# Cross-attention on raw token turns, with part of the preparation moved into the wave and the walk back

## The edit

Slot embeddings: the load is issued behind the context; the squares and the root run on ScalarE during the wave, the scales on VectorE at the first step of the walk back, and their transposes on TensorE in the walk back. The first ten distance rows are formed inside the context stage, and the wave's first step runs ahead of the last store. Cross-attention: the first-half weights are centred (multiplied by I - 1/D) and scaled by the gate in the walk back, and means and biases are formed there too. Raw token tiles are turned instead of normalised ones, three of them before the last tile's second layer and one after it; the factor 1/std is applied when the product is added. The last tile's copies around `w2` are cut in halves, one of them on ScalarE. Before the experts, three tiles are normalised on ScalarE, the fourth on VectorE.

```diff
-    DSPANS = [(0, 1), (1, DG)] + [(n, n + DG) for n in range(DG, STEPS, DG)]
+    DSPANS = [(n, n + DG) for n in range(0, STEPS, DG)]
+    EARLY = 2
+    EARLY_AT = 7
+    SLOTS_AT = 7
+    EARLY_T = 3
-        squares = region_x[:, 3536:3536 + 4 * TC * D].rearrange(...)
+        squares = region_x[:, 0:4 * TC * D].rearrange(...)
-    SIGN_LAG, EXIT_LAG, WEIGH_LAG = 4, 5, 6
+    SIGN_LAG, EXIT_LAG, WEIGH_LAG = 3, 4, 5
...
 SP: for u in range(UN): ... context loads ...
-                if u == 5:
-                    sp.dma_start(se_n[:, :, :], ...)
+            sp.dma_start(se_n[:, :, :], ...)
...
 ACT, context stage: for u in range(UN + 1):
-                if u == 8:   # 4 squares, root
-                if u == 11:  # 4 scaled copies of se_n
+                if u == EARLY_AT + 2:
+                    distances(0, 7)
+                if u == UN:
+                    distances(1, 7)
...
 ACT, wave: for n in range(WEIGH_LAG + NSP):
+                if n == SLOTS_AT:
+                    # 4 squares, root
+            # behind the loop: 4 scaled copies of se_n, se_t, the gates' tanh
+            act.wait_ge(means_ps, 1)
+            a.activation(wc_t[:, 0, :], bank(3)[:, 0:D], ACT.Copy, scale=tgx[:, 1:2]).then_inc(means_up, 1)
+            act.wait_ge(means_ps, 1 + B)
+            a.activation(means_s[...], bank(4), ACT.Copy, scale=tgx[:, 1:2]).then_inc(means_up, 1)
...
 ACT, tail
-            for n in (3, 4):
-                for h in range(2):
-                    roots(n, h)
-                    tokens_out(n, 2 * h)
-                    tokens_out(n, 2 * h + 1)
+            roots(3, 0, EARLY_T)
+            tiles_out(3, RAW_BANK, 0, EARLY_T)
+            act.wait_ge(y_ps, TT + 1)
+            a.activation(y_t[:, Q // 2:Q, (TT - 1) * P:TT * P], bank(Y_BANKS[1])[...], ACT.Copy).then_inc(y_side, 1)
+            tiles_out(3, RAW_BANK, EARLY_T, TT)
+            roots(3, EARLY_T, TT)
+            def normalised(t):
+                act.wait_ge(shift_up, t // 2 + 1)
+                a.activation(xn_s[:, t, :], x_s[:, t, :], ACT.Identity, scale=fac[:, t:t + 1],
+                             bias=shift[:, t:t + 1]).then_inc(xn_up, 1)
+            roots(4, 0, 2)
+            normalised(0)
+            normalised(1)
+            tiles_out(4, PAIR_BANKS[0], 0, 2)
+            roots(4, 2, 4)
+            normalised(2)
+            tiles_out(4, PAIR_BANKS[1], 2, 4)
...
 PE, context stage
+            def step_rows(n, at):
+                s0, s1 = DSPANS[n]
+                pe.wait_ge(prod_up, min(2 * UN, 2 * PAIRS * (n + 1)))
+                for s in range(s0, s1):
+                    last = T.transpose(bank(at)[:, (s - s0) * N:(s - s0 + 1) * N], prod[0:N, :, s], ident[0:N, 0:N])
+                last.then_inc(dist_ps, 1)
+                if u == EARLY_AT:
+                    step_rows(0, 7)
+                if u == UN + 1:
+                    pe.wait_ge(relu_up, 1)
+                    step_rows(1, 7)
...
 PE, walk back
+            slots_by_feature()
+            T.matmul(bank(3)[:, 0:D], center[:, :], wc_t[:, 0, :], start=True, stop=True).then_inc(means_ps, 1)
+            # for each batch: 3 matmuls of csum_g with wc_t[:, 1], 1 of the bias, into bank 4
...
 PE, tail
-            mean_and_bias(1)
+            for t in range(EARLY_T):
+                tokens_turned(t)          # transposes x_s, waits f0_used
             by_hidden(TT - 1)
-            mean_and_bias(0)
-            transpose_tokens(3, 0)
-            transpose_tokens(3, 1)
-            second_layer(TT - 1)
             token_part(0)
             token_part(1)
-            mean_and_bias(2)
-            mean_and_bias(3)
-            keep_warm(NORM_WARM[1], 0)
-            transpose_tokens(3, 2)
-            transpose_tokens(3, 3)
-            keep_warm(NORM_WARM[1], 0)
+            second_layer(TT - 1)
             token_part(2)
-            token_part(3)
-            keep_warm(NORM_WARM[2], 0)
+            keep_warm(NORM_WARM[1], 4)
+            tokens_turned(EARLY_T)
+            keep_warm(NORM_WARM[1], 4)
+            token_part(EARLY_T)
+            keep_warm(NORM_WARM[2], 4)     # 4 in place of 2
...
 DVE, context stage and walk back
             for u in range(UN + 2):
                 if u >= 2:
                     store_products(u - 2)
                 if u < UN:
                     add_squares(u)
-                if u == 10:
-                    slot_scales()
+                if u == UN:
+                    dve.wait_ge(prod_ps, UN)
+                    wave_step(0)
+            v.tensor_copy(move_w[:, :, 0:1], ...)      # stood ahead of the stage before
+            for s in range(1, STEPS):
+                wave_step(s)
+            # walk back, first step: slot_scales()
...
 DVE, tail; for t in 0, 1, 2: as before, then
+                variances(t, t + 1)
+                with_means(t)             # xn_s = x_s + means_s
+            v.tensor_copy(z_s[:, 0:half], bank(SUM_BANKS[t % 2])[:, 0:half]).then_inc(z_up, 1)
+            v.tensor_copy(z_s[:, half:HID], bank(SUM_BANKS[t % 2])[:, half:HID]).then_inc(z_up, 1)
+            factors(3, 0, 0, EARLY_T)
+            v.tensor_copy(y_t[:, 0:Q // 2, t * P:(t + 1) * P], bank(2)[...]).then_inc(y_up, 1)
+            add_attended(0)               # x_s = product * fac + xn_s
+            add_attended(1)
-            add_soft(TT - 1)
-            variances(1)
-            add_attended(0)
-            normalise(3, 1)
-            variances(0)
-            normalise(4, 0)
-            add_attended(1)
-            variances(1)
-            normalise(4, 1)
+            add_soft(t)
+            variances(t, t + 1)
+            variances(0, 2)
+            add_attended(2)
+            with_means(t)
+            factors(3, 1, EARLY_T, TT)
+            add_attended(t)
+            factors(4, 0, 0, 2)
+            shifts(0)
+            variances(2, 4)
+            factors(4, 1, 2, 4)
+            shifts(1)
+            normalise(t, xn_last)
```

More of the change, by code:

```diff
@@ L63, in gated_stack @@
     DG = 5
-    DSPANS = [(0, 1), (1, DG)] + [(n, n + DG) for n in range(DG, STEPS, DG)]
+    DSPANS = [(n, n + DG) for n in range(0, STEPS, DG)]
+    EARLY = 2
+    EARLY_AT = 7
+    assert DG * EARLY <= 2 * TC and DG <= TC
     ND = len(DSPANS)
@@ L75, in gated_stack @@
     WARM_AT = 8
-    KEYS_WARM, MASK_WARM, NORM_WARM = 20, 7, (1, 2, 2)
+    KEYS_WARM, MASK_WARM, NORM_WARM = 20, 7, (1, 2, 4)
     TAIL_C = 4
-    XT_BANKS = {2: (5, 6, 7, 0), 3: (0, 1, 2, 3), 4: (4, 5, 6, 7)}
+    XT_BANKS = {2: (5, 6, 7, 0)}
+    RAW_BANK = 5
+    XA_BANKS = (6, 6, 2, 0)
+    PAIR_BANKS = (7, 5)
+    Y_BANKS = (2, 0)
+    EARLY_T = 3
     H_BANKS = (5, 6, 7, 0)
@@ L171, in gated_stack @@
         csum_g = sb("csum_g", [P, B, THIRDS])
-        csum = sb("csum", [P, B])
-        csum_b = sb("csum_b", [P, B, SP])
+        means_s = sb("means_s", [P, TT, D])
+        center = sb("center", [P, P])
+        shift = sb("shift", [P, TT])
         gx_b = sb("gx_b", [P, 2])
@@ L264, in gated_stack @@
         exp_ps = sem("exp_ps")
-        csum_up = sem("csum_up")
+        means_ps = sem("means_ps")
+        means_up = sem("means_up")
+        shift_up = sem("shift_up")
+        xn_last = sem("xn_last")
+        y_side = sem("y_side")
         tg_up = sem("tg_up")
@@ L482, in _, with roots @@
             a = nc.scalar
-            def roots(n, h):
-                pair = slice(2 * h, 2 * h + 2)
-                act.wait_ge(var_up, 4 * (n - 1) + 2 * h + 2)
+            def roots(n, t0, t1):
+                tiles = slice(t0, t1)
+                act.wait_ge(var_up, 4 * (n - 1) + t1)
                 if n == 2:
-                    a.activation(vr[:, 0, pair], mv[:, pair, 1], ACT.Sqrt)
-                a.activation(vr[:, 1, pair], mv[:, pair, 1], ACT.Sqrt, bias=eps[:, 0:1]).then_inc(root_up, 1)
+                    a.activation(vr[:, 0, tiles], mv[:, tiles, 1], ACT.Sqrt)
+                a.activation(vr[:, 1, tiles], mv[:, tiles, 1], ACT.Sqrt, bias=eps[:, 0:1]).then_inc(root_up, 1)
             def tokens_out(n, t, scale=1.0):
@@ L496, in tokens_out, with tiles_out @@
                              scale=scale).then_inc(xt_up, 1)
+            def tiles_out(n, at, t0, t1):
+                act.wait_ge(xt_ps, TT * (n - 1) + t1)
+                a.activation(xt_s[:, t0 * P:t1 * P], bank(at)[:, t0 * P:t1 * P], ACT.Copy).then_inc(xt_up, t1 - t0)
             act.wait_ge(consts, 4)
@@ L525, in rows_out, with distances @@
                              bias=bb_n[:, q:q + 1]).then_inc(rows_up, 1)
+            def distances(n, at):
+                act.wait_ge(dist_ps, n + 1)
+                s0, s1 = DSPANS[n]
+                rows = cost[:, 1 + s0:1 + s1, 1:R]
+                a.activation(rows, spread(at, s1 - s0), ACT.Relu).then_inc(relu_up, 1)
+                act.wait_ge(relu_up, n + 1)
+                a.activation(rows, rows, ACT.Sqrt).then_inc(dist_up, 1)
             for u in range(UN + 1):
@@ L535, in _ @@
                     rows_out(u - 1)
-                if u == 8:
```

(233 more changed lines are left out.)

28 lines of the change are left out of this document (13 added, 15 removed).

## The program it belongs to

```python
x = x + tanh(g_xattn[0]) * align(ctx, ln(x))       # DTW: distances, wave of path costs, walk back, sum by path
x = x + tanh(g_ffn[0])   * soft_mixture(ln(x))     # slots, dispatch, combine; 512 slots, w1, w2
x = x + tanh(g_xattn[1]) * (ln(x) @ W[:, :128].T + mean(ctx, axis=1) @ W[:, 128:].T + b)
x = x + tanh(g_ffn[1])   * top2_experts(ln(x))     # 8 experts, 128 -> 512 -> 128
# ln(t) = (t - mean(t)) / sqrt(var(t) + 1e-5), over the features
```

## The kernel as it stood

| | before |
|---|---|
| time, median of 3 | 290.94 us (290.82 to 291.04) |
| the profiled execution's own time | 291.17 us |
| its span | 289.2 us |
| PE / DVE / ACT / POOL busy | 224.0 / 192.0 / 143.5 / 34.6 us |
| mean granted TensorE clock | 0.917 of full |

### One profiled run, no edit

The page is one execution under the profiler, slowest core; times in us unless marked ns, Lnnn a source line. Parts: engine busy times, 40 slices in busy tenths (PEclk is TensorE's granted clock), DMA queues, the critical chain, the costliest instruction groups (busy, mean ns, idle before and its releaser), DMA issues.

```text
span 289.2 us, 4063 instructions
## 1 busy us (share of the span) xinstructions
PE 224.0 (77%) x1230; PEld 135.5 (47%) x1230; DVE 192.0 (66%) x926; ACT 143.5 (50%) x299; POOL 34.6 (12%) x35
## 2 busy tenths in 40 slices
PE   7799989787786680000039999999999999999995
PEld 7555648444443240000029994533444795455554
DVE  7597887999999968888887977941121645221125
ACT  5677867575675370000041847785547164454330
POOL 7699840000001000000000000000000000000000
PEclk9999995999999997555559999999999999999999
DMA  6999808000000008000000000000000000430001
GB/s 142 222 214 222 211 10 275 15 3 0 0 1 1 0 3 290 0 1 0 1 0 0 3 2 0 0 2 0 0 0 3 0 2 1 121 137 0 0 0 34
DMA packets 19204, 13.86 MB, mean 48 GB/s; under 512 B 1893, under 2 KB 17006, under 8 KB 19182
## 3 DMA queue, kind: packets, MB, share of 16 engines
q1 hardware_dynamic: 19182, 13.60, 18.6%
HBM read 13.35 MB, written 0.24 MB: 47 GB/s over the span
## 4 chain that ended last, share of the span: by engine, by line
PE 50%; DVE 37%; SPq 6%; issue 4%; DMA 2%; ACT 1%; DVEq 0%
DVE region_w L1179 9%; PE ps L981 7%; PE ps L991 7%; DVE xsq_s L1200 6%; PE ps L870 5%; PE ps L881 5%; SPq L383 5%; DVE xsq_s L1194 4%; PE ps L801 4%; DVE xsq_s L1193 4%; DVE region_w L1171 3%; DVE region_x L1174 3%; DVE region_x L1163 2%; DMA ctx_n<-in_ctx_dram 2%; PE ps L699 2%
## 5 line engine op out<-in xcount | busy, mean ns | idle before, releaser
L790 PE MATMUL ps<-keys_x,ones 128*100 128x344 f32 x4 | 2.6, 802 | 41.3 <-ACT keys_x L587 41.3
L656 ACT ACTIVATE region_x<-ps,b_t 128x448 f32<-128x448 f32 x32 | 19.8, 633 | 21.5 <-PE ps L981 19.2
L466 POOL TENSOR_TENSOR region_x<-ctx_n 100x1280 f32<-100x1280 f32 x12 | 27.8, 2320 | 5.7 <-DVE bb_n L1107 3.7
L639 ACT ACTIVATE region_x<-ps,d_inv 128x512 f32<-128x512 f32 x32 | 19.3, 687 | 13.4 <-PE ps L870 13.4
L1179 DVE TENSOR_TENSOR_SCAN region_w<-region_x,region_w 128x100 f32<-128x100 f32 x50 | 21.3, 426 | 3.6 <-ACT region_w L557 1.3
L1321 DVE SCALAR_TENSOR_TENSOR region_d<-ps,b_t,region_d 128x448 f32<-128x448 f32 x7 | 4.7, 683 | 28.1 <-PE ps L991 22.5
L1200 DVE CUSTOM_DVE_ANT_0 xsq_s<-xsq_s,region_x 128x101 f32<-128x101 f32 x70 | 18.6, 265 | 5.9 <-ACT region_x L574 2.0
L981 PE MATMUL ps<-xt_s,region_x 128*128 128x448 f32 x56 | 22.3, 541 | 0.0
L991 PE MATMUL ps<-region_x,region_w 128*128 128x448 f32 x56 | 22.2, 539 | 0.0
L563 ACT ACTIVATE region_x<-region_x,tiny 128x500 bf16<-128x500 bf16 (+2 forms) x15 | 10.3, 684 | 22.3 <-DVE region_x L1163 22.3
L587 ACT ACTIVATE keys_x<-keys,lane_sel 128x43 f32<-128x43 f32 x8 | 1.9, 316 | 38.9 <-DVE keys L1200 38.9
(11 more groups left out here) (194 smaller groups left out, 478.3 us busy)
## 6 DMA issues: line engine op xcount, KB each, us to landing
ctx_n<-in_ctx_dram SPq DMA_DIRECT2D x24, 240.0 KB
region_x<-in_L_ffn_W_dram SPq DMA_DIRECT2D x1, 2048.0 KB, 9.3
region_d<-wt_rows SPq DMA_DIRECT2D x8, 224.0 KB, 4.9
w_s<-in_L_ffn_w_dram SPq DMA_DIRECT2D x2, 256.0 KB, 4.3
ctx_n<-in_ctx_dram SPq DMA_DIRECT2D x24, 10.0 KB
se_n<-n_L_ffn_slot_embeds_dram SPq DMA_DIRECT2D x1, 256.0 KB, 6.0
x_s<-in_x_dram SPq DMA_DIRECT2D x2, 112.0 KB
out_dram<-x_s SPq DMA_DIRECT2D x4, 56.0 KB
```

Of the source, the lines that this page charges most:

```text
L466: g.tensor_tensor(squares[0:N, u % 2, :, :, :], rows, rows, ALU.mult).then_inc(sq_up, 1)
L639: a.activation(h_s[:, n % NHR, :], bank(H_BANKS[n % 4]), ACT.Gelu, scale=d_inv[:, k, 2 * t + h:2 * t + h + 1]).then_inc(h_up, 1)
L656: a.activation(tokens(ht_s[:, e % 2, q, :]), bank(hidden_bank(n))[:, 0:B * S].rearrange("p (b s) -> p b s", b=B), ACT.Gelu, bias=b1_t[:, n ...
```

## Forecast, written ahead of the run

One chain of stages, each with its own limit, wave and walk back bound by VectorE step by step; 290.9 less 1.2 (first joint) less 0.7 (second joint) gives 289.0 us, range 287.8 to 290.4.

## On the chip

Change in run time: -1.1%.

The changed kernel takes 287.71 us (287.29 to 287.81), the kernel before beside it 290.88 us; the ratio is 0.9889, interval 0.9872 to 0.9906. It is 3.2 us faster, where 1.9 us and a range down to 287.8 us were forecast. The profiled execution took 287.29 us; its span is 285.3 us.

A forecast was written before the change was run, and what follows sets the result against it.

The forecast's parts named there:

- the two joints that were named: Hand-over from distance products to alignment wave, 1.2 us saved; cross-attention between soft mixture and experts, 0.7 us saved.
- The work moved into the wave and the walk back: Slot scales, centred weights, means and biases for ScalarE and TensorE fill time in which these wait; counted as nothing.
- the first joint: Hand-over from distance products to alignment wave: second scan at 45.0 us instead of 46.19, 1.2 us saved.
- The early work: Ahead of the last store: five early transposes cost TensorE about 0.63 us, the wave's first step some 0.9 us on VectorE.
- The hand-over behind the last store: Before the second scan, only a small copy, shuffle, minimum and scan remain; some 0.8 us by the sum.
- The load: Slot load no longer ahead of the seventh unit, whose transposes waited 0.63 us for data; that wait is saved.
- The slot scales: At the first joint they leave VectorE, saving 0.43 us and a reciprocal, counted as 0.6 us.
- The tail's size: Last sums to first expert, 10.8 us before: shorter second layer and normalising, first-expert half in front; only 0.7 us saved.
- the copies in halves: Cross-attention: splitting the copies in halves ends the second layer about 0.4 us earlier.
- The rival that was priced: Reordered tail idles TensorE, its clock halves at the experts' start, costing 3 us: 292.0 us; slower overall given 0.09.

## Afterwards

### Why the prediction was wrong in size

**Direction and places were right.** The kernel became faster at the two joints that were named, between the context stage and the wave and between the soft mixture and the experts; the stretches behind them shifted whole. The work moved into the wave and the walk back was counted as nothing, and that holds: from the wave's second scan to the walk's last step it is 110.68 us before and 110.66 us in the changed kernel.

**The main cause of the outcome** is the first joint. With its parts alone, and the old tail, the kernel took 288.97 us, 1.92 us less than the 290.89 us before. Of this 0.84 us is the slot load that no longer stands ahead of the seventh unit's context (from the sixth unit's transposes to the seventh's 2.50 us for 3.34; with this part alone the kernel took 290.04 us, 0.85 less; put back into the changed kernel, the stretch was 3.31 us again; over all profiles with the load in front the gap is 0.52 to 0.84 us). About 1.05 us is the early distances with the hoisted wave step (from the seventh unit to the second scan 20.7 us for 21.78; alone 289.71 us, 1.18 less).

The Trainium skill says on this, in "DMA: Bandwidth & Descriptors", section "Queues, rings and completion order", that each DMA engine consumes a queue's descriptors in ring order. The trace agrees: the seventh unit waits 0.36 to 0.63 us for its data in the profiles with the load in front of it, and not in those with it behind.

**The step that failed** is the first joint's sum, 1.2 us where 1.92 us were measured; its worst term is the cost of the early work. The sum counted a wait of 0.63 us saved and "TensorE gives about that back for five early transposes", 0.6 us saved by the scales that leave VectorE, 0.9 us paid for the hoisted wave step ahead of the last store, and put the second scan at 45.0 us. Worked out from these terms, that leaves some 0.8 us from the last store to the second scan, 1.5 us less than the 2.32 us before. Term by term:

- **The early work, charged 1.5 us, cost some 0.85 us.** The transposes (0.65 us on TensorE) and the hoisted step (some 0.9 us on VectorE) were added as if they stood in one line. Behind the last store 1.90 us are gone, and over the stretch that holds both costs 1.03 to 1.09 us. Before, VectorE stood 0.44 us in front of the last store waiting for TensorE, and the hoisted step fills that: the last two pairs of stores started 1.24 us apart and now start 1.64 us apart, so the step costs 0.40 us.
- **The hand-over behind the last store**, some 0.8 us by the sum, is 0.43 us.
- **The load**, credited with a wait of 0.63 us, shrank the gap between units by 0.84 us, and all of it reached the end.
- **The slot scales**, credited with 0.6 us, added nothing: with the slot work alone moved, the stretch in which they stood stayed 21.78 us, because VectorE then waits for GpSimd's squares.

Against the sum that is 0.7, 0.4 and 0.2 us more and 0.6 us less, which makes the 1.9 us.

**The tail's size came out**, and partly by luck. 0.7 us were forecast, and its stretch fell from 10.96 to 10.27 us. Of this 0.41 us is reached at the end of the second layer (3.48 us behind the last sums before, 3.07 us now), where 0.4 us were forecast for the copies in halves. But with the new tail alone the stretch fell to 9.99 us, 0.97 us less: in the changed kernel ScalarE's copy of the first three turned tiles starts 0.37 us behind the turns, and 0.09 us with the tail alone. The forecast did not have these 0.28 us, and why the copy starts later was not tried.

First joint and tail make 1.92 + 0.69 = 2.61 us, and the changed kernel timed a second time was 2.65 us faster than the kernel before beside it (288.16 us, inside the range of the forecast). By that timing the total would have lain in the range with the same error of 0.7 us in the first joint.

**The rest** of the first timing's 3.2 us, about half a us, is not the change's as far as the runs show: the changed kernel's own profiles, at 287.29 and 288.56 us, differ by 1.27 us, and 1.10 us of that is there when the sixth unit's transposes start (19.85 and 20.95 us), with the same instructions up to that point. 0.39 us is there already at GpSimd's first square, which starts at 9.40 us in the first profile and at 9.79 us in the second, as in the kernel before. What makes this start early or late was not tried.

**The rival that was priced**, a halved clock at the start of the experts, did not come: the page's granted clock is at nine tenths or more in every slice from the mask matmuls on.

### What to carry to other kernels

At a hand-over between stages, draw the last two units on each engine's own line and sum only what ends last; costs that fall on different engines, or into a wait that the page shows (0.44 us on TensorE ahead of the last store), do not simply add: here 1.5 us so counted were 0.85 us. A load put in a queue ahead of data that is needed sooner costs the gap it opens, here 0.52 to 0.84 us. When one wait is taken out, look which engine ends last next: with the slot work alone moved it was GpSimd, and time freed on VectorE went into waiting for it. When profiles of the same code differ at their start, measure from a landmark inside each profile.

### What the runs showed of the hardware

A tiny operation of VectorE can last until the GpSimd operation beside it has ended. The scale of 128x4 slot factors takes 0.17 us in the walk back of the changed kernel, where GpSimd is idle. In the kernel before it took 0.43 us and ended at 39.58 us, when GpSimd's last square ended (34.79 + 4.77 = 39.56). In the run with the tail alone it took 1.04 us, until GpSimd's square ended at 39.10; this is on the chain of that stage, whose second stretch is 22.65 us. The timelines of the tail alone, then of the changed kernel:

```profile
36.78 2.32 POOL L477 TENSOR_TENSOR region_x<-ctx_n 100x1280 f32<-100x1280 f32 x1
38.09 1.04 DVE L1206 TENSOR_SCALAR se_r<-se_r 128x4 f32<-128x4 f32 x1
```

```profile
103.06 0.17 DVE L1220 TENSOR_SCALAR se_r<-se_r 128x4 f32<-128x4 f32 x1
```

The Trainium skill, "SBUF — State Buffer", section "SBUF: two separate sides", says that VectorE and GpSimd share a port pair, which a GpSimd operation, or a VectorE operation in a two-port mode or with two inputs in SBUF, holds for its whole length, while the other is blocked. These rows agree with that; which mode the scale ran in they do not show. So a small operation on VectorE beside GpSimd's squares is not always small: here 0.17 us became 1.04 us.

TensorE's warm-up ahead of the mask matmuls also differs between runs. The same 40 matmuls took 5.25 us in the changed kernel and 6.29 us with the tail alone. The timelines of the changed kernel and of the tail alone:

```profile
148.44 5.25 PE L718 MATMUL ps<-ident,ones 128*128 128x128 f32 x40
```

```profile
151.35 6.29 PE L712 MATMUL ps<-ident,ones 128*128 128x128 f32 x40
```

The windows of 1 us with the tail alone; the columns are the stretch, its length, busy time of TensorE, its weight load, VectorE, ScalarE and GpSimd, the granted clock, and the DMA share and rate:

```profile
153.00:154.00 1.00, 1.00 (x7) 1.00 (x6) 0.77 (x9) 0.00 (x0) 0.00 (x0) 0.50 0.00 0
154.00:155.00 1.00, 1.00 (x7) 1.00 (x7) 0.89 (x7) 0.00 (x0) 0.00 (x0) 0.58 0.00 0
155.00:156.00 1.00, 1.00 (x11) 1.00 (x10) 0.88 (x7) 0.00 (x0) 0.00 (x0) 1.00 0.00 0
```

The granted clock was at half, 1.2 GHz, until past 154 us, while TensorE was busy without a gap from 149 us on. In the changed kernel it was at full, 2.4 GHz, from 150 us on, with TensorE busy from 146.06 us. From the walk's last step to the first update of `x_s` it was 13.87 us with the tail alone and 13.47 us in the changed kernel. With the slot load put back it was 13.95 us, though that kernel has the changed kernel's instructions in this stage, so these 0.4 to 0.5 us are not made by the change.
